# A graph layer on eight cores: the split of the distance operands moved from VectorE to GpSimd

## The chip, the cores and the metric

The kernel runs on the 8 NeuronCores of one Trainium2 chip. Each core works on 4 of the 32 graphs and nothing is exchanged between cores. The metric is the device time of the slowest core in microseconds (us). Engine names in the profile: PE is TensorE's matmul, PEld its weight load, DVE is VectorE, ACT is ScalarE, POOL is GpSimd, SP is SyncE.

## The reference

Two graph layers follow each other, each behind a layer norm and a relu and each added to its input. The part that the change touches is in the first layer: every row of `h` gets a 3-element embedding `s`, and the message passing is weighted by the squared distance between embeddings.

```python
s = x @ w_se.T + b_se                                   # 256 rows x 3
sq = jnp.sum(s * s, axis=-1)
dist = sq[:, :, None] + sq[:, None, :] - 2.0 * jnp.einsum('bnd,bmd->bnm', s, s)
A = jnp.exp(-dist) * mask
msg = jax.nn.relu(x @ w_msg.T + b_msg)
x_nmp = jnp.einsum('bnm,bmd->bnd', A, msg)
```

Around it stand a convolution over the rows (17 taps, 128 x 128 each), a GRU cell fed by the convolution and the messages, and then the second layer, an attention with a masked softmax.

## The kernel before, in words

Each engine has one instruction stream, written out by hand in the order in which it runs. Nothing is scheduled by a program; an instruction waits on semaphores, and all that stands behind it on its engine waits with it. The four graphs b = 0 to 3 form two pairs k = 0, 1. A matmul operand that must keep float32 precision is split in two parts of the rounded type fp32r (a high part, which is a cast, and a low part, which is the rest), and three products are summed. VectorE and ScalarE share these casts and subtractions.

The distance of a pair goes this way:

- TensorE's `messages(b)` leaves the embeddings in PSUM; VectorE's `emb_(b)` (L718) copies them into `emb[k]`, 128 partitions x 12 elements for the pair (4 row tiles x 3).
- `embedding(k)` (L726 to L740) builds `lr[k]`, in which each row has the high and low parts of `s` for the left and the right side of the product, and the high and low parts of the sum of squares. It has eight small instructions: two casts, a square, two subtractions, a sum of squares, a cast, a subtraction. Three semaphores cut them into groups of three, three, one and one. Its last instruction increments `lr_done`.
- TensorE's `lrT_(k)` (L1073) waits for `lr_done` and transposes `lr[k]`. ScalarE's `dist_operands(k)` (L481) copies the result into `dl` and `dr` in four instructions, and `messages_out` for graph 1 (L221) follows it. TensorE's `dist(b)` (L1082) multiplies `dl` by `dr`; for pair 0 it stands behind an explicit wait for `msg_done[1]`. Then come ScalarE's exponential, VectorE's `edge_product(b)` (L268) with the adjacency, and TensorE's `nmp(b)` (L1090).

GpSimd has little to do. After its memsets it runs `rstd1_(b)` for each graph: an addition of epsilon (L378) and a power (L384) that gives the reciprocal standard deviation, for which VectorE's `xn1_(b)` (L680) waits. `rstd1_(b)` itself waits for VectorE's `moments1(b)` (L670, L674). `gate_consts()` (L399 to L404) makes four bias vectors. `late_constants()` (L408 to L412) fills two matrices.

VectorE's order around the first split is: `xn1_(2)`, `embedding(0)`, `moments1(3)`, `sums_rest(2)`, `sums_rest(1)`, `odd_rest(0)`, `sums_rest(3)`, `xn1_(3)`, `gate_rest(2)`, `gate_rest(0)`, `edge_product(0)`. The `..._rest` ones are the low parts of weights (L311, L321, L340), each one subtraction with both inputs in SBUF. GpSimd's order is `rstd1_(0)`, `rstd1_(1)`, `rstd1_(2)`, `gate_consts()`, `rstd1_(3)`, `late_constants()`, and then `rstd2_` and `imag_` of the second layer. TensorE's order ahead of `lrT_(0)` is convolution work (L1097) for pair 0, and `hT_(3)` (L1050), which transposes what `xn1_(3)` made, comes later.

Of the kernel before, what the change touches and what calls it, by code (L numbers as in the profile page):

```python
# [7 lines left out]
P = 128  # L8
G = 2
PAIRS = B_CORE // G  # L10
NT = N // P
T = G * NT
# [13 lines left out]
S = 3  # L26
SE = D + S
SE_EVEN = SE + SE % 2
Q = 32
LR = 4 * S + 4  # L30
# [33 lines left out]
def build(nc, x, adj, adj_t, small, mid, att_in, w_taps0, w_taps1, w_taps2, w_taps3, w_gates, out):  # L64
    fp32 = mybir.dt.float32
    f32r = mybir.dt.float32r
    ALU = mybir.AluOpType
# [3 lines left out]
    with ctx:  # L71
# [6 lines left out]
        def two(name, shape, dt=fp32):  # L78
            return [sb(f"{name}{k}", shape, dt) for k in range(PAIRS)]

        def sem(name):
            return ctx.enter_context(nc.semaphore(name))

        def sems(name, count):
            return [sem(f"{name}{i}") for i in range(count)]
# [35 lines left out]
        emb, emb_sq, emb_q = two("emb", [P, T, S]), two("emb_sq", [P, T, S]), two("emb_q", [P, T, 1])  # L121
        lr = two("lr", [P, T, 2, Q])
# [35 lines left out]
        def ps_rows(n):  # L158
# [7 lines left out]
        ident_zero, ident_made, eps_made, half_made, pads_made, ones_made, dist_zero, dist_consts, dist_padded = (  # L166
            sem(n) for n in ("ident_zero", "ident_made", "eps_made", "half_made", "pads_made", "ones_made", "dist_zero",
                             "dist_consts", "dist_padded"))
# [13 lines left out]
        msg_mm, emb_done, msg_done = sem("msg_mm"), sem("emb_done"), sems("msg_done", B_CORE)  # L182
        emb_hi_done, emb_q_done, q_hi_done, lr_done, lrT_mm, lrT_done = (
            sem(n) for n in ("emb_hi_done", "emb_q_done", "q_hi_done", "lr_done", "lrT_mm", "lrT_done"))
# [188 lines left out]
        @block.gpsimd  # L373
        def _(pool):
            def rstd1_(b):
                pool.wait_ge(mv1_done, b + 1)
                pool.wait_ge(eps_made, 1)
                pool.tensor_tensor(var1[b][:, 0:NT], mv1[b][:, :, 1], eps[:, :], ALU.add).then_inc(var1_done, 1)  # L378
                pool.wait_ge(var1_done, b + 1)
                pool.wait_ge(half_made, 1)  # L380
                if b == NORMS_WITH:
                    pool.wait_ge(bn_step, 1)
                width = NT + 2 if b == NORMS_WITH else NT
                pool.tensor_tensor(rstd1[b][:, 0:width], var1[b][:, 0:width], half[:, 0:width],  # L384
                                   ALU.pow).then_inc(rstd1_done, 1)

            def rstd2_(b):
                pool.wait_ge(mv2_done, b + 1)
                pool.tensor_tensor(var2[b][:, :], mv2[b][:, :, 1], eps[:, :], ALU.add).then_inc(var2_done, 1)  # L389
                pool.wait_ge(var2_done, b + 1)  # L390
                pool.tensor_tensor(rstd2[b][:, :], var2[b][:, :], half[:, 0:NT], ALU.pow).then_inc(rstd2_done, 1)

            def imag_(b):
                pool.wait_ge(mag2_done, NT * (b + 1))
                pool.tensor_tensor(imag[b][:, :], mag2[b][:, :], half[:, 0:NT], ALU.pow).then_inc(imag_done, 1)  # L395

            def gate_consts():
                pool.wait_ge(small_loaded, 16)
                pool.tensor_tensor(gate_t[:, :], vecs[:, BI_R:BI_Z + 1], vecs[:, BH_R:BH_Z + 1],  # L399
                                   ALU.add).then_inc(gate_step, 1)  # L400
                pool.wait_ge(gate_step, 1)
                pool.tensor_scalar(gate_b[:, :], gate_t[:, :], 0.5, 0.0, ALU.mult, ALU.add)
                pool.tensor_scalar(in_b[:, :], vecs[:, BI_N:BI_N + 1], -1.0, 0.0, ALU.mult, ALU.add)
                pool.tensor_scalar(hn_b[:, :], vecs[:, BH_N:BH_N + 1], 0.5, 0.0,  # L404
                                   ALU.mult, ALU.add).then_inc(biases_made, 1)

            def late_constants():
                pool.memset(half_ident[:, :], 0.0)  # L408
                pool.memset(half_center[:, :], -0.5 / D).then_inc(late_fill, 1)
                pool.wait_ge(late_fill, 1)  # L410
                for made, on in ((half_ident, 0.5), (half_center, 0.5 - 0.5 / D)):
                    last = pool.affine_select(out=made[:, :], in_=made[:, :], compare_op=ALU.not_equal, fill=on,  # L412
                                              base=0, pattern=[[-1, P]], channel_multiplier=1)
                last.then_inc(late_consts, 1)

            def dist_pads(k):
                for side in (dl[k], dr[k]):
                    last = pool.memset(side[:, :].bitcast(fp32), 0.0)
                last.then_inc(dist_padded, 1)

            pool.memset(ident[:, :], 0.0).then_inc(ident_zero, 1)
            pool.wait_ge(ident_zero, 1)
            pool.affine_select(out=ident[:, :], in_=ident[:, :], compare_op=ALU.not_equal, fill=1.0,  # L423
                               base=0, pattern=[[-1, P]], channel_multiplier=1).then_inc(ident_made, 1)
            pool.memset(eps[:, :], LN_EPS).then_inc(eps_made, 1)
            pool.memset(half[:, :], -0.5).then_inc(half_made, 1)
            for k in range(PAIRS):
                pool.memset(c1[k][:, :, 0:N + 2:N + 1], 0.0)
                pool.memset(c1_diff[k][:, 1, :, H:H + 1], 0.0)
                for padded in (cv_hi[k], cv_lo[k]):  # L430
                    pool.memset(padded[:, :, :, 0:REACH].bitcast(fp32), 0.0)
                    last = pool.memset(padded[:, :, :, REACH + H:REACH + H + REACH].bitcast(fp32), 0.0)
            last.then_inc(pads_made, 1)
            for k in range(PAIRS):
                last = pool.memset(lr[k][:, :, :, :], 0.0)
            last.then_inc(dist_zero, 1)
            pool.wait_ge(dist_zero, 1)
            for k in range(PAIRS):
                pool.memset(lr[k][:, :, 1, LR - 4:LR - 2], -0.5)
                last = pool.memset(lr[k][:, :, 0, LR - 2:LR], -0.5)  # L440
            last.then_inc(dist_consts, 1)
            dist_pads(0)
            dist_pads(1)
            rstd1_(0)
            rstd1_(1)
            rstd1_(2)
            gate_consts()
            rstd1_(3)
            late_constants()
            rstd2_(0)  # L450
            rstd2_(1)
            imag_(0)
            rstd2_(2)
            imag_(1)
            rstd2_(3)
            imag_(2)
            imag_(3)
# [208 lines left out]
        def _(dve):  # L666
# [50 lines left out]
                dve.wait_ge(msg_mm, b + 1)  # L717
                dve.tensor_copy(emb[k][:, g * NT:(g + 1) * NT, :], ps_tiles(BANK_MSG[b])[:, :, D:SE]).then_inc(emb_done, 1)  # L718

            def embedding(k):  # L720
                dve.wait_ge(emb_done, G * (k + 1))
                dve.wait_ge(dist_consts, 1)
                emb_2 = emb[k][:, :, :].unsqueeze(2).broadcast_to([P, T, 2, S])
                left = lr[k][:, :, 0, 0:4 * S].rearrange("p t (h c s) -> p t h c s", h=2, c=2)
                right = lr[k][:, :, 1, 0:4 * S].rearrange("p t (c h s) -> p t h c s", h=2, c=2)
                dve.tensor_copy(left[:, :, 0].bitcast(f32r), emb_2)  # L726
                dve.tensor_copy(right[:, :, 0].bitcast(f32r), emb_2)
                dve.tensor_tensor(emb_sq[k][:, :, :], emb[k][:, :, :], emb[k][:, :, :], ALU.mult).then_inc(emb_hi_done, 1)
                dve.wait_ge(emb_hi_done, k + 1)
                dve.tensor_tensor(left[:, :, 1], emb_2, left[:, :, 0], ALU.subtract)  # L730
                dve.tensor_tensor(right[:, :, 1], emb_2, right[:, :, 0], ALU.subtract)
                dve.reduce_sum(emb_q[k][:, :, :], emb_sq[k][:, :, :], mybir.AxisListType.X).then_inc(emb_q_done, 1)
                dve.wait_ge(emb_q_done, k + 1)
                sides = lr[k][:, :, :, :].rearrange("p t a q -> p t (a q)")
                q_hi = sides[:, :, LR - 4:LR - 1 + Q:Q + 2]
                q_lo = sides[:, :, LR - 3:LR + Q:Q + 2]
                q_2 = emb_q[k][:, :, :].broadcast_to([P, T, 2])
                dve.tensor_copy(q_hi.bitcast(f32r), q_2).then_inc(q_hi_done, 1)
                dve.wait_ge(q_hi_done, k + 1)
                dve.tensor_tensor(q_lo, q_2, q_hi, ALU.subtract).then_inc(lr_done, 1)  # L740

            def n_lo_(b):
                dve.wait_ge(n_hi_done, b + 1)
                dve.tensor_tensor(n_lo[b][:, :], ps_cols(BANK_NMP[b]), n_hi[b][:, :].bitcast(fp32),
# [153 lines left out]
            sums_rest(dve, 0)  # L898
            tap_sums(1)
            xn1_(2)  # L900
            embedding(0)
            moments1(3)
            sums_rest(dve, 2)
            sums_rest(dve, 1)
# [24 lines left out]
            c_lo_(1)  # L929
            n_lo_(1)  # L930
            c1_lo(dve, 1)
            embedding(1)
            gated(0)
            candidate(0)
            keep_(0)
# [559 lines left out]
```

## Time and profile before

| what | value |
|---|---|
| median of 3 runs | 75.0 us |
| lowest and highest run | 74.82 and 75.24 us |
| profiled execution: span of its slowest core, core 4 | 73.1 us |
| spans of the eight cores | 72.3 to 73.1 us |
| PE busy | 64.9 us (89%), 468 instructions |
| DVE busy | 58.6 us (80%), 217 instructions |
| ACT busy | 45.1 us (62%), 130 instructions |
| POOL busy | 17.2 us (23%), 58 instructions |

The span runs from the first to the last instruction of a core. For the profiled execution the profile gives the span alone; the median of the runs lies 1.9 us above it, and that is taken here as what lies around the span in a run. In the views of the trace, a row of a timeline has its start, its length and its engine, the line of the kernel, the operation, what it writes and reads, and, in brackets, the idle time ahead of it on its engine with what ended that. Two instructions of one engine can overlap in such a view by about 0.1 us, as the next is begun before the last one's write has ended.

### The profile page before, as it was taken

To read this page: it belongs to the slowest core of one execution; us is meant where nothing else is said; L and a number is where in the kernel's file an instruction comes from. 1 tells how busy PE (TensorE), PEld (TensorE's weight loads), DVE (VectorE), ACT (ScalarE), POOL (GpSimd) and SP (SyncE) were. 2 spreads that over 40 slices of the span, in tenths; PEclk is the share of its full clock that TensorE was granted. 3 is DMA by queue.
4 is the path that set the end of the run, shared out by engine and by line. 5 is a ranking of instruction groups with operands and counts; after the bars stand their busy time and mean duration, and the time that the engine had idled before them with its cause. 6 is when DMAs were issued, how large, how long until landed. Compare 5 with 4: busy or idle time off the path is not lost.

```text
span 73.1 us, 1642 instructions; the slowest of 8 cores (72.3 to 73.1 us)
## 1 busy us (share of the span) xinstructions
PE 64.9 (89%) x468; PEld 60.3 (82%) x468; DVE 58.6 (80%) x217; ACT 45.1 (62%) x130; POOL 17.2 (23%) x58
## 2 busy tenths in 40 slices
PE   1996498999989999999999999999999999889800
PEld 1994287999879999999999999999999889658600
DVE  0163779989999999959294999897989899999950
ACT  0600399535889948256508353269839899999920
POOL 5995100192730000000000600401122643300000
PEclk9999999999999999999999999999999999999999
DMA  0998999898100000000000000000000000000223
GB/s 7 260 157 268 287 333 317 283 336 266 50 4 0 0 0 4 0 9 0 0 0 0 0 0 9 0 0 0 0 0 4 0 0 9 0 0 0 88 85 114
DMA packets 2888, 5.29 MB, mean 72 GB/s; under 512 B 320, under 2 KB 1728, under 8 KB 2880
## 3 DMA queue, kind: packets, MB, share of 16 engines
q1 hardware_dynamic: 2592, 4.99, 23.2%
q10 hardware_dynamic: 288, 0.20, 0.9%
q8 instruction: 4, 0.07, 0.4%
q14 instruction: 4, 0.03, 0.3%
HBM read 4.66 MB, written 0.52 MB: 71 GB/s over the span
## 4 chain that ended last, share of the span: by engine, by line
PE 68%; DVE 10%; DMA 7%; issue 5%; ACT 3%; POOL 1%; ACTq 1%; DVEq 1%; POOLq 0%
PE bank L1097 24%; DMA smalls<-small_dram 7%; PE bank L1041 6%; PE bank L1039 6%; PE bank L1040 6%; PE bank L1237 5%; PE bank L1090 5%; PE bank L1233 2%; PE bank L1082 2%; POOL rstd L384 1%; PE bank L1050 1%; PE bank L1056 1%; DVE msg L303 1%; DVE xn L868 1%; DVE edge L849 1%
## 5 line engine op out<-in xcount | busy, mean ns | idle before, releaser
L389 POOL TENSOR_TENSOR var<-mv,eps 128x2 f32<-128x2 f32 x4 | 0.9, 218 | 27.2 <-DVE mv L816 27.2
L1045 PE MATMUL bank<-ident 128*128 128x128 f32 x26 | 4.8, 367 | 1.5 <-POOL ident L423 1.5
L1045 PEld LDWEIGHTS bank<-ident 128*128 128x128 f32 x26 | 4.6, 279 | 1.5 <-POOL ident L423 1.5
L1258 PE MATMUL bank<-r_t,raw 128*128 128x128 f32 x32 | 5.3, 292 | 0.3 <-ACT raw L218 0.3
L1097 PE MATMUL bank<-cv_hi,c_wl 128*128 128x256 f32 x34 | 5.4, 289 | 0.0
L1097 PE MATMUL bank<-cv_hi,c_wh 128*128 128x256 f32 x34 | 5.3, 285 | 0.0
L395 POOL TENSOR_TENSOR imag<-mag,half 128x2 f32<-128x2 f32 x4 | 3.1, 775 | 8.9 <-ACT adjT L530 8.9
L1097 PE MATMUL bank<-cv_lo,c_wh 128*128 128x256 f32 x34 | 5.1, 288 | 0.0
L1258 PEld LDWEIGHTS bank<-r_t,raw 128*128 128x128 f32 x32 | 4.1, 190 | 1.1 <-ACT raw L218 0.9
L221 ACT ACTIVATE hT<-bank 128x256 f32<-128x256 f32 x4 | 1.5, 385 | 5.6 <-PE bank L1050 5.5
L1097 PEld LDWEIGHTS bank<-cv_hi,c_wl 128*128 128x128 f32 x34 | 4.6, 189 | 0.1
L1097 PEld LDWEIGHTS bank<-cv_lo,c_wh 128*128 128x128 f32 x34 | 4.5, 189 | 0.1
L1097 PEld LDWEIGHTS bank<-cv_hi,c_wh 128*128 128x128 f32 x34 | 4.6, 189 | 0.0
L1237 PE MATMUL bank<-z_t 128*128 128x256 f32 x16 | 4.3, 384 | 0.0
L1090 PE MATMUL bank<-edge,msg 128*128 128x256 f32 x16 | 4.1, 378 | 0.0
L540 ACT ACTIVATE edge<-edge,rmin 128x256 f32<-128x256 f32 x8 | 4.0, 505 | 0.0
L842 DVE SCALAR_TENSOR_TENSOR edge<-bank,imag,edge 128x256 f32<-128x256 f32 x8 | 3.6, 479 | 0.6 <-PE bank L1243 0.6
L268 DVE TENSOR_TENSOR edge<-edge,adjT 128x512 f32<-128x512 f32 x4 | 2.7, 686 | 1.6 <-ACT edge L488 1.5
L492 ACT ACTIVATE n_hi<-bank 128x256 fp32r<-128x256 f32 x4 | 1.5, 385 | 4.0 <-PE bank L1090 4.0
L1097 PE MATMUL bank<-cv_lo,c_sh 128*128 128x256 f32 x18 | 3.7, 297 | 0.3 <-DVE cv_lo L231 0.3
L670 DVE BATCH_NORM_STATS2 stat<-x_in 128x6 f32<-128x128 f32 x8 | 1.9, 280 | 2.4 <-DMA x_in<-x_dram 2.4
L1039 PE MATMUL bank<-h_hi,g_wh 128*128 128x256 f32 x12 | 3.8, 318 | 0.0
(180 smaller groups left out, 230.5 us busy)
## 6 DMA issues: line engine op xcount, KB each, us to landing
adjT<-adj_t_dram SPq DMA_DIRECT2D x2, 512.0 KB, 9.2
adj_in<-adj_dram SPq DMA_DIRECT2D x2, 512.0 KB, 11.9
raw<-w_taps_dram SPq DMA_DIRECT2D x3, 256.0 KB, 6.6
g_w<-w_gates_dram SPq DMA_DIRECT2D x1, 576.0 KB, 9.9
out_dram<-msg SPq DMA_DIRECT2D x4, 128.0 KB, 2.0
x_in<-x_dram SPq DMA_DIRECT2D x3, 128.0 KB, 6.8
raw<-w_taps_dram SPq DMA_DIRECT2D x1, 320.0 KB, 6.0
mids<-mid_dram SPq DMA_DIRECT2D x1, 196.0 KB, 4.6
```

The costliest lines, as they stand in the source:

```text
L268: eng.tensor_tensor(edge[b][:, :, :], edge[b][:, :, :], adjT[k][:, g * NT:(g + 1) * NT, :], ALU.mult).then_inc(edge_done[b], 1)
L395: pool.tensor_tensor(imag[b][:, :], mag2[b][:, :], half[:, 0:NT], ALU.pow).then_inc(imag_done, 1)
L540: act.activation(att[b][:, t, :], att[b][:, t, :], ACT.Exp, scale=-1.0, bias=rmin[b][:, t:t + 1], accum_out=rsum[b][:, t:t + 1]).then_inc( ...
L842: dve.scalar_tensor_tensor(att[b][:, t, :], ps_cols(BANK_IMAG[b]), imag[b][:, t:t + 1], att[b][:, t, :], ALU.mult, ALU.mult).then_inc(an_d ...
L1039: pe.matmul(out, w_hi, v_hi, start=start, stop=False, skip_group_check=shared)
L1040: pe.matmul(out, w_hi, v_lo, start=False, stop=False, skip_group_check=shared)
L1041: return pe.matmul(out, w_lo, v_hi, start=False, stop=stop, skip_group_check=shared)
L1045: pe.matmul(bank[:, n, 0:P], ident[:, :], ident[:, :], start=True, stop=True)
L1090: last = pe.matmul(ps_cols(BANK_NMP[b]), msg[b][:, m, :], edge[b][:, m, :], start=(m == 0), stop=(m == NT - 1))
L1097: last = pe.matmul(out, (w_lo if term == LH else w_hi)[:, m, :], (v_lo if term == HL else v_hi)[:, :, of], start=(start and n == 0), stop= ...
L1237: pe.matmul(ps_cols(BANK_SCORE[NT * b + t]), xpT[b][:, t * P:(t + 1) * P], xpT[b][:, :], start=True, stop=True).then_inc(score_mm, 1)
L1258: last = pe.matmul(bank[:, BANK_PV[NT * b + t], 0:D], probT[b][:, m, t * P:(t + 1) * P], h2b[b][:, m, :], start=(m == 0), stop=(m == NT - 1))
```

## The change

`embedding(k)` leaves VectorE's stream and is written into GpSimd's, with the same tiles and semaphores. The sum of squares, which was one reduction over 3 elements, is two additions with a semaphore between them, so it has nine instructions for a pair. `embedding(0)` stands on GpSimd between `rstd1_(2)` and `gate_consts()`, and `embedding(1)` behind `late_constants()`.

```diff
+            def embedding(k):
+                pool.wait_ge(emb_done, G * (k + 1))
+                pool.wait_ge(dist_consts, 1)
...
+                pool.tensor_copy(left[:, :, 0].bitcast(f32r), emb_2)
+                pool.tensor_copy(right[:, :, 0].bitcast(f32r), emb_2)
+                pool.tensor_tensor(emb_sq[k][:, :, :], emb[k][:, :, :], emb[k][:, :, :], ALU.mult).then_inc(emb_hi_done, 1)
+                pool.wait_ge(emb_hi_done, k + 1)
+                pool.tensor_tensor(left[:, :, 1], emb_2, left[:, :, 0], ALU.subtract)
+                pool.tensor_tensor(right[:, :, 1], emb_2, right[:, :, 0], ALU.subtract)
+                pool.tensor_tensor(emb_q[k][:, :, :], emb_sq[k][:, :, 0:1], emb_sq[k][:, :, 1:2], ALU.add).then_inc(emb_q_done, 1)
+                pool.wait_ge(emb_q_done, 2 * k + 1)
+                pool.tensor_tensor(emb_q[k][:, :, :], emb_q[k][:, :, :], emb_sq[k][:, :, 2:3], ALU.add).then_inc(emb_q_done, 1)
+                pool.wait_ge(emb_q_done, 2 * k + 2)
...
+                pool.tensor_copy(q_hi.bitcast(f32r), q_2).then_inc(q_hi_done, 1)
+                pool.wait_ge(q_hi_done, k + 1)
+                pool.tensor_tensor(q_lo, q_2, q_hi, ALU.subtract).then_inc(lr_done, 1)
+
             def late_constants():
...
             rstd1_(2)
+            embedding(0)
             gate_consts()
             rstd1_(3)
             late_constants()
+            embedding(1)
             rstd2_(0)
...
-                dve.reduce_sum(emb_q[k][:, :, :], emb_sq[k][:, :, :], mybir.AxisListType.X).then_inc(emb_q_done, 1)
-                dve.wait_ge(emb_q_done, k + 1)
...
             xn1_(2)
-            embedding(0)
             moments1(3)
...
             c1_lo(dve, 1)
-            embedding(1)
             gated(0)
```

On GpSimd, from the third `rstd1_` on, the order before was this (L378 and L384 are one `rstd1_`, L399 to L404 are `gate_consts()`):

```order
L378 TENSOR_TENSOR var<-mv,eps 128x2
L384 TENSOR_TENSOR rstd<-var,half 128x2
L399 TENSOR_TENSOR gate_t<-smalls 128x2
L402 TENSOR_SCALAR gate_b<-gate_t 128x2
L403 TENSOR_SCALAR in_b<-smalls 128x1
L404 TENSOR_SCALAR hn_b<-smalls 128x1
L378 TENSOR_TENSOR var<-mv,eps 128x2
L384 TENSOR_TENSOR rstd<-var,half 128x2
```

From the same place the order of the change is this (L413 to L429 are `embedding(0)`):

```order
L378 TENSOR_TENSOR var<-mv,eps 128x2
L384 TENSOR_TENSOR rstd<-var,half 128x2
L413 CAST lr<-emb 128x4x6
L414 CAST lr<-emb 128x4x2x3
L415 TENSOR_TENSOR emb_sq<-emb 128x12
L417 TENSOR_TENSOR lr<-emb,lr 128x4x6
L418 TENSOR_TENSOR lr<-emb,lr 128x4x2x3
L419 TENSOR_TENSOR emb_q<-emb_sq 128x4
L421 TENSOR_TENSOR emb_q<-emb_q,emb_sq 128x4
L427 CAST lr<-emb_q 128x4x2
L429 TENSOR_TENSOR lr<-emb_q,lr 128x4x2
L399 TENSOR_TENSOR gate_t<-smalls 128x2
```

Nine instructions now stand ahead of the four of `gate_consts()`, and so ahead of the fourth `rstd1_`, which comes behind those.

On VectorE, from the last sum of taps (L712) on, the order before was this (L680 is `xn1_(2)`, L726 to L740 are `embedding(0)`, L670 and L674 are `moments1(3)`):

```order
L712 TENSOR_TENSOR c_s<-raw 128x256
L680 TENSOR_SCALAR xn<-x_in,mv,rstd 128x128 x2
L726 CAST lr<-emb 128x4x6
L727 CAST lr<-emb 128x4x2x3
L728 TENSOR_TENSOR emb_sq<-emb 128x12
L730 TENSOR_TENSOR lr<-emb,lr 128x4x6
L731 TENSOR_TENSOR lr<-emb,lr 128x4x2x3
L732 TENSOR_REDUCE emb_q<-emb_sq 128x4
L738 CAST lr<-emb_q 128x4x2
L740 TENSOR_TENSOR lr<-emb_q,lr 128x4x2
L670 BN_STATS stat<-x_in 128x6 x2
L674 BN_AGGR mv<-stat 128x2 x2
```

From the same place it is this with the change, down to `xn1_(3)` and the first `gate_rest` (the lines from 691 on stand 26 or 4 lines further down than before):

```order
L738 TENSOR_TENSOR c_s<-raw 128x256
L706 TENSOR_SCALAR xn<-x_in,mv,rstd 128x128 x2
L696 BN_STATS stat<-x_in 128x6 x2
L700 BN_AGGR mv<-stat 128x2 x2
L311 TENSOR_TENSOR c_sl<-c_s,c_sh 128x256 x2
L321 TENSOR_TENSOR c_wl<-raw,c_wh 128x4x128
L311 TENSOR_TENSOR c_sl<-c_s,c_sh 128x256
L706 TENSOR_SCALAR xn<-x_in,mv,rstd 128x128 x2
L340 TENSOR_TENSOR g_wl<-g_w,g_wh 128x384 x2
```

`moments1(3)` and the four subtractions behind it follow `xn1_(2)` directly.

## Rows read from the trace of the kernel before

**Rows 1.** Windows: time from and to, length, then busy time (instructions) by engine.

```profile
12.00:18.00 6.00, 6.00 (x50) 5.88 (x51) 5.61 (x25) 3.37 (x9) 2.38 (x6) 1.00 0.95 301
...
22.00:30.00 8.00, 8.00 (x61) 7.71 (x60) 8.00 (x24) 5.85 (x15) 0.00 (x0) 1.00 0.00 1
30.00:37.00 7.00, 7.00 (x59) 6.94 (x59) 4.61 (x18) 3.57 (x8) 0.00 (x0) 1.00 0.01 2
```

**Rows 2.** Waits of PE: total us, times, longest.

```profile
PE bank L1250 <- DVE edge L842: 0.3, 1, 0.3
...
PE bank L1082 <- ACT msg L221: 0.2, 1, 0.2
```

**Rows 3.** The chain that ended last, in order of time: start, length, what.

```profile
11.76 0.14 issue
11.90 4.92 PE bank L1097 x39
...
17.17 1.08 PE bank L1097 x9
18.25 0.23 PE bank L1073 x2
```

**Rows 4.** Timeline of DVE, 14 to 21 us.

```profile
14.22 0.79 DVE L331 TENSOR_TENSOR c_wl<-raw,c_wh 128x640 fp32r<-128x640 f32 x1
14.93 0.55 DVE L311 TENSOR_TENSOR c_sl<-c_s,c_sh 128x384 fp32r<-128x384 f32 x1
...
16.60 0.21 DVE L726 CAST lr<-emb 128x24 fp32r<-128x24 f32 x1
...
17.58 0.18 DVE L740 TENSOR_TENSOR lr<-emb_q,lr 128x8 f32<-128x8 f32 x1
17.67 0.48 DVE L670 BATCH_NORM_STATS2 stat<-x_in 128x6 f32<-128x128 f32 x2
...
18.35 0.73 DVE L311 TENSOR_TENSOR c_sl<-c_s,c_sh 128x256 fp32r<-128x256 f32 x2
19.00 0.69 DVE L321 TENSOR_TENSOR c_wl<-raw,c_wh 128x512 fp32r<-128x512 f32 x1
19.60 0.42 DVE L311 TENSOR_TENSOR c_sl<-c_s,c_sh 128x256 fp32r<-128x256 f32 x1
19.93 0.60 DVE L680 TENSOR_SCALAR xn<-x_in,mv,rstd 128x128 f32<-128x128 f32 x2
```

**Rows 5.** Timeline of POOL, 14 to 21 us.

```profile
14.38 0.68 POOL L378 TENSOR_TENSOR var<-mv,eps 128x2 f32<-128x2 f32 x1 [6.81 <-DVE mv L674]
15.15 0.89 POOL L384 TENSOR_TENSOR rstd<-var,half 128x2 f32<-128x2 f32 x1
16.01 0.19 POOL L399 TENSOR_TENSOR gate_t<-smalls 128x2 f32<-128x2 f32 x1
16.29 0.19 POOL L402 TENSOR_SCALAR gate_b<-gate_t 128x2 f32<-128x2 f32 x1
16.45 0.32 POOL L403 TENSOR_SCALAR in_b<-smalls 128x1 f32<-128x1 f32 x1
...
18.52 0.28 POOL L378 TENSOR_TENSOR var<-mv,eps 128x2 f32<-128x2 f32 x1 [1.58 <-DVE mv L674]
...
20.39 0.29 POOL L412 TENSOR_SCALAR_AFFINE_SELECT half_center<-half_center 128x128 f32<-128x128 f32 x1
```

**Rows 6.** Timeline of PE: the transpose of pair 0, hT_(3), the transpose of pair 1.

```profile
18.09 0.38 PE L1073 MATMUL bank<-ident,lr 128*128 128x128 f32 x2
...
21.82 0.38 PE L1050 MATMUL bank<-ident,xn 128*128 128x128 f32 x2
...
33.09 0.38 PE L1073 MATMUL bank<-ident,lr 128*128 128x128 f32 x2
```

**Rows 7.** Timeline of DVE around the split of pair 1.

```profile
27.58 0.16 DVE L718 COPY emb<-bank 128x6 f32<-128x6 f32 x1
...
31.93 0.42 DVE L774 TENSOR_TENSOR r_t<-bank,r_t 128x256 f32<-128x256 f32 x1 [0.15 <-ACT z_t L515]
```

More of the change, by code:

```diff
@@ L405, in gate_consts @@
                                    ALU.mult, ALU.add).then_inc(biases_made, 1)
+            def embedding(k):
+                pool.wait_ge(emb_done, G * (k + 1))
+                pool.wait_ge(dist_consts, 1)
+                emb_2 = emb[k][:, :, :].unsqueeze(2).broadcast_to([P, T, 2, S])
+                left = lr[k][:, :, 0, 0:4 * S].rearrange("p t (h c s) -> p t h c s", h=2, c=2)
+                right = lr[k][:, :, 1, 0:4 * S].rearrange("p t (c h s) -> p t h c s", h=2, c=2)
+                pool.tensor_copy(left[:, :, 0].bitcast(f32r), emb_2)
[8 more added lines that the diff above has]
+                pool.wait_ge(emb_q_done, 2 * k + 2)
+                sides = lr[k][:, :, :, :].rearrange("p t a q -> p t (a q)")
+                q_hi = sides[:, :, LR - 4:LR - 1 + Q:Q + 2]
+                q_lo = sides[:, :, LR - 3:LR + Q:Q + 2]
+                q_2 = emb_q[k][:, :, :].broadcast_to([P, T, 2])
+                pool.tensor_copy(q_hi.bitcast(f32r), q_2).then_inc(q_hi_done, 1)
+                pool.wait_ge(q_hi_done, k + 1)
+                pool.tensor_tensor(q_lo, q_2, q_hi, ALU.subtract).then_inc(lr_done, 1)
             def late_constants():
@@ L718, in emb_ @@
                 dve.tensor_copy(emb[k][:, g * NT:(g + 1) * NT, :], ps_tiles(BANK_MSG[b])[:, :, D:SE]).then_inc(emb_done, 1)
[L720 to L731, printed above, removed]
-                dve.reduce_sum(emb_q[k][:, :, :], emb_sq[k][:, :, :], mybir.AxisListType.X).then_inc(emb_q_done, 1)
-                dve.wait_ge(emb_q_done, k + 1)
[L734 to L740, printed above, removed]
             def n_lo_(b):
```

## The prediction, as it was put on record

> **What bounds the kernel now.** I read the windows first, to see which engine leaves no room. TensorE is busy 6.00 of 6.00 us from 12 to 18, 8.00 of 8.00 from 22 to 30 and 7.00 of 7.00 from 30 to 37; VectorE has work for 4.61 us in the last of these [rows 1]. Then the waits of TensorE, to see who holds it up once the convolution runs: VectorE for 0.3 us, with the `edge` of the second layer, and ScalarE for 0.2 us with `msg` ahead of `dist(0)` [rows 2]. Last the chain that ended last: it runs over TensorE from 11.90 us on and goes through the transpose of `lr` for pair 0 (`lrT_(0)`), which it reaches from the convolution in front of it and not from VectorE [rows 3]. Behind that transpose stand ScalarE's four copies and the `msg` for which `dist(0)` waits [rows 2]. So two things hold for every edit here. Work taken off VectorE shortens nothing unless TensorE or that chain waited for it. Anything that makes TensorE wait at `lrT_(0)` moves all that is behind, as nothing there stands idle to take it up.
>
> **What the change removes.** On VectorE the split of pair 0 ran from 16.60 to 17.58 + 0.18 = 17.76, and what follows starts at 17.67 [rows 4]. So 17.67 - 16.60 = 1.07 us come off its stream, and about as much for pair 1 near 31 us. Who gets them? For pair 0 nobody: the work behind is `moments1(3)` and low parts of weights, for which TensorE waits nowhere [rows 2]. For pair 1 `gated(0)` and `candidate(0)` follow, and `candidate(0)` at 31.93 already stood idle for 0.15 us for ScalarE's `z_t` [rows 7], which comes from TensorE. So I count 0 for both. If that cover were gone, at most the 0.3 us of TensorE's wait for `edge` could come back.
>
> **What it adds on GpSimd for pair 0: the start.** `rstd1_(2)` ends at 15.15 + 0.89 = 16.04, and the next instruction began at 16.01 [rows 5]. `emb` of both graphs has been there since before 14 us. So the nine instructions begin at about 16.02, 0.58 us ahead of VectorE's eight. That is the head start, and it has to pay for everything below.
>
> **The price of one.** The trace has no cast and no product of two tiles on GpSimd, and no two-input operation on more than 4 elements. The nearest rows are an addition on 2 elements at 0.19 us and a scalar operation at 0.19 us as the lower bound, and 0.29 us for a select over 128 elements as the upper one for this size [rows 5]. An instruction behind one of its own that it waits for starts 16.29 - 16.01 = 0.28 us behind it, one that waits for nothing 16.45 - 16.29 = 0.16 us [rows 5]. At 4 to 24 elements these lie near the lower bound; I take 0.20 us for a free step and 0.30 for a bound one. The starts are then 16.02, 16.22, 16.42, (bound) 16.72, 16.92, 17.12, (bound) 17.42 for the second addition, and without disturbance 17.72 and 18.02 for the last two, with an end at 18.22.
>
> **The disturbance.** GpSimd's addition at 14.38 took 0.68 us instead of 0.19. It ended at 15.06, which is 0.13 us after VectorE went from one two-input subtraction (14.22) to the next (14.93) [rows 4, 5]. The one at 18.52 took 0.28 us and ended at 18.80, again some 0.12 us after the border between the two subtractions that began at 18.35, about 18.68 [rows 4, 5]. Behind `xn1_(2)`, `in_b` at 16.45 took 0.32 [rows 5]. I read this so: a small GpSimd instruction that meets a two-input VectorE instruction ends 0.13 us behind that one's border. What VectorE runs then is its old row of subtractions, earlier by 1.07 us: 17.28 (two of 256), border 17.61, then 17.93 (512 elements), 18.53 (256), and its end at 18.86; before 17.28 there are only the norm and the statistics. The second addition (17.42) then ends at 17.61 + 0.13 = 17.74, the last cast (17.82) at 18.06, and the last subtraction (18.14) falls into the long one and ends at 18.53 + 0.13 = **18.66**, against 17.76 before.
>
> The page SBUF — State Buffer of the Trainium skill, section "Practical consequences", states this as a rule: a VectorE instruction with two SBUF inputs contends with a GpSimd instruction that reads SBUF, and a lock holds the second to issue. The trace agrees (0.68 against 0.19 us). By undisturbed rows the split would end at 18.22, which costs TensorE 0.28 us; by the rule, as by the two disturbed rows, it ends at 18.66. The page GPSIMD Engine Reference, section "Elementwise — side-by-side cycle accounting", states 2.6 cycles per element for a two-input operation; at its 1.2 GHz that is an estimate of 0.05 us for 24 elements, no run here shows it, and the two 24-element subtractions would then end the chain at the same border.
>
> **What that costs on TensorE.** `lrT_(0)` began at 18.09 [rows 6]. From a VectorE result to TensorE's start the chain has 0.14 us of issue [rows 3], so before, it could have begun at 17.76 + 0.14 = 17.90; the slack is 0.19 us. Now it begins at 18.66 + 0.14 = 18.80. The stall is 18.80 - 18.09 = 0.71 us. ScalarE's four copies, `msg` and `dist(0)` hang on it one behind the other and move by the same.
>
> **What is queued behind it.** On GpSimd `gate_consts()` and `rstd1_(3)` now come behind the split. The former took 16.01 to about 16.93, the latter about 1.0 us undisturbed, and `xn1_(3)` waits for it. VectorE reaches `xn1_(3)` at 18.86, stands idle, starts at 18.66 + 0.92 + 1.0 + 0.03 = 20.61, and ends with its 0.60 us at 21.21, where it ended at 20.53 before [rows 4]. That is 0.68 us later, while TensorE is 0.71 later, so towards TensorE nothing has changed: `hT_(3)`, at 21.82 before [rows 6], has about 1.3 us left, and the weights and `edge_product(0)` behind `xn1_(3)` keep their distance. The two are coupled: whatever delays the split delays both alike. This wait costs nothing, though in a view of waits it will be the largest new one (1.7 us).
>
> **Pair 1.** `emb` is complete at 27.58 + 0.16 = 27.74 [rows 7], with the shift at 28.4. Nine instructions, each ending at the border of one of VectorE's operations of 0.33 to 0.6 us, take 3 to 4 us, until 31.4 to 32.4. TensorE wants `lr` at 33.09 + 0.7 = 33.8 [rows 6]. Hidden, with over 1 us to spare; if each took the 0.68 us of the disturbed addition and 0.08 between, it would be 6.8 us and cost 1.6.
>
> **The sum.** -0 (VectorE) + 0.71 (stall) + 0 (`xn1_(3)`) + 0 (pair 1) = +0.71 us on a span of 73.1, which makes 73.8; with the 1.9 us around it, against the median of 75.0, **75.7 us**.
>
> **The rivals.**
> 1. *The split just makes it.* The last three instructions end one border earlier (17.30, 17.74, 18.06), if the first six go at 0.16 and 0.28: then the second addition starts before 17.28. TensorE starts at 18.20, the stall is 0.11 and the time 75.1. For it: `gate_b` at 16.29 was not disturbed at all by `xn1_(2)`. Against it: `in_b` was, and 24 elements are more than 2. Chance 0.25, with all ends up to a stall of 0.37.
> 2. *GpSimd is slower than its rows.* Casts to fp32r, four-dimensional patterns or the disturbance cost more. One border late gives an end at 18.99 and a stall of 1.04; at the upper bound of 0.29 us + 0.09 for each of nine, 16.02 + 3.42 = 19.44, a stall of 1.5 and 76.5 us; and if the borders let nobody in until VectorE runs dry at 18.86 with five still to do at 0.28, it is 20.3 and 77.3. Chance 0.25 for a stall above 0.95.
> 3. *The other side: faster.* The place is TensorE's wait for `edge` in the second layer: if VectorE's 1.07 us survive its idle times after 31 us and the split makes it, that wait goes and the time is 75.0 - 0.3 = 74.7; with the idle 0.15 us at `candidate(0)` too, 74.55. It decides only if the stall is under 0.1 us and VectorE's backlog, not its partners, sets `candidate(0)`. That idle time speaks against it. Chance 0.05.
> 4. *The wait at `xn1_(3)` reaches TensorE.* It needs over 1.3 us on top of the shift at `hT_(3)`, which the coupling excludes unless `rstd1_(3)` itself takes three times its time. Counted under 2.
>
> **How the numbers follow.** My forecast (stall of 0.4 to 0.95 us, 75.4 to 75.95) has 0.45, the first rival 0.25, the second 0.25, the third 0.05. A measurement of this kernel tells about 0.5%, 0.38 us, from no change. So faster 0.05, same 0.25, slower 0.70. The range leaves out the third rival and the far end of the second: with a little for the spread of the runs, 74.9 to 76.9.
>
> **What would show it.** In the trace after: `lrT_(0)` begins at about 18.8 behind a wait of TensorE for GpSimd of about 0.7 us; L429 ends near 18.66 and its last three instructions are longer than 0.25 us each; VectorE idles about 1.7 us for `rstd` ahead of `xn1_(3)`, and TensorE does not idle at `hT_(3)`; `lrT_(1)` has no wait. Wrong would be: no wait at `lrT_(0)`; a wait of TensorE at `lrT_(1)` or `hT_(3)`; or single GpSimd instructions above 0.4 us where VectorE runs nothing with two inputs.

## The result, and the profile after

The changed kernel takes 75.81 us in the median of 4 runs (75.75 to 76.54), the one before 75.0 (74.82 to 75.24, also 4 runs). The ratio is 1.0124 with a 95% interval of 1.0063 to 1.0184: slower by 0.8 us where 0.7 was forecast. Some runs of these kernels are slower than the rest, with a lower granted clock on a core or more; the medians in this document hold all runs, and the ratios leave the slow ones out. The span of the profiled execution is 73.8 us on its slowest core, core 5, against 73.1 before.

That core reached this stretch 0.14 to 0.15 us later than the one shown of before (the disturbed addition of `rstd1_(2)` starts at 14.53, not 14.38 [rows 5]). So 0.14 us is to be taken from each time below before it is set beside a time of before.

First GpSimd from `rstd1_(2)` to `rstd1_(3)` in the timeline (start, length, engine, line, operation); L413 to L429 are the split of pair 0.

```profile
14.53 0.68 POOL L378 TENSOR_TENSOR var<-mv,eps 128x2 f32<-128x2 f32 x1 [6.80 <-DVE mv L700]
15.29 0.89 POOL L384 TENSOR_TENSOR rstd<-var,half 128x2 f32<-128x2 f32 x1
16.14 0.20 POOL L413 CAST lr<-emb 128x24 fp32r<-128x24 f32 x1
16.28 0.20 POOL L414 CAST lr<-emb 128x24 fp32r<-128x24 f32 x1
16.44 0.20 POOL L415 TENSOR_TENSOR emb_sq<-emb 128x12 f32<-128x12 f32 x1
16.72 0.23 POOL L417 TENSOR_TENSOR lr<-emb,lr 128x24 f32<-128x24 f32 x1
16.91 0.24 POOL L418 TENSOR_TENSOR lr<-emb,lr 128x24 f32<-128x24 f32 x1
17.10 0.20 POOL L419 TENSOR_TENSOR emb_q<-emb_sq 128x4 f32<-128x4 f32 x1
17.38 0.48 POOL L421 TENSOR_TENSOR emb_q<-emb_q,emb_sq 128x4 f32<-128x4 f32 x1
17.93 0.27 POOL L427 CAST lr<-emb_q 128x8 fp32r<-128x8 f32 x1
18.28 0.53 POOL L429 TENSOR_TENSOR lr<-emb_q,lr 128x8 f32<-128x8 f32 x1
18.77 0.37 POOL L399 TENSOR_TENSOR gate_t<-smalls 128x2 f32<-128x2 f32 x1
...
19.96 0.70 POOL L384 TENSOR_TENSOR rstd<-var,half 128x2 f32<-128x2 f32 x1
```

The same stretch on VectorE:

```profile
17.25 0.25 DVE L700 BATCH_NORM_AGGREGATE mv<-stat 128x2 f32<-128x6 f32 x2
17.41 0.73 DVE L311 TENSOR_TENSOR c_sl<-c_s,c_sh 128x256 fp32r<-128x256 f32 x2
18.06 0.68 DVE L321 TENSOR_TENSOR c_wl<-raw,c_wh 128x512 fp32r<-128x512 f32 x1
18.67 0.42 DVE L311 TENSOR_TENSOR c_sl<-c_s,c_sh 128x256 fp32r<-128x256 f32 x1
20.69 0.60 DVE L706 TENSOR_SCALAR xn<-x_in,mv,rstd 128x128 f32<-128x128 f32 x2 [1.61 <-POOL rstd L384]
```

Read the two together. As long as VectorE runs `xn1_(2)` and the statistics (until 17.41), the first six of the nine take 0.20 to 0.24 us. From 17.41 on, VectorE runs subtractions with two inputs in SBUF, and each of the last three GpSimd instructions ends 0.12 to 0.14 us behind a border of these, that is the moment at which VectorE goes from one to the next: L421 at 17.86 behind the border at about 17.74, L427 at 18.20 behind 18.06, L429 at 18.81 behind 18.67. The split ends at 18.81, which is 18.67 on the scale of before, where VectorE had it ready at 17.76 [rows 4].

Then TensorE's timeline, from the convolution ahead of the transpose (L1075) to the first distance product and `hT_(3)` (L1052), and its waits (us in total, times, longest).

```profile
17.88 0.52 PE L1099 MATMUL bank<-cv_hi,c_sl 128*128 128x256 f32 x3
18.87 0.44 PE L1075 MATMUL bank<-ident,lr 128*128 128x128 f32 x2 [0.47 <-POOL lr L429]
...
21.34 0.51 PE L1084 MATMUL bank<-dr,dl 128*128 128x256 f32 x2
...
22.64 0.38 PE L1052 MATMUL bank<-ident,xn 128*128 128x128 f32 x2
```

```profile
PE bank L1052 <- DVE xn L706: 1.7, 2, 1.0
...
PE bank L1075 <- POOL lr L429: 0.5, 1, 0.5
PE bank L1252 <- DVE edge L846: 0.3, 1, 0.3
PE bank L1260 <- ACT raw L218: 0.3, 1, 0.3
PE bank L1099 <- DVE cv_lo L231: 0.3, 1, 0.3
```

One wait is new, that for `lr`. (The 1.7 us for `xn` lie ahead of 9 us, where the kernel before has 1.6.) The view says 0.47 us, counted from the modelled end of the last matmul. By starts, three convolution matmuls take 0.36 us (17.73 to 18.09 in the kernel before), so the transpose was due at 17.88 + 0.36 = 18.24 and came at 18.87: 0.63 us late. The first distance product comes 21.34 - 0.14 - 20.51 = 0.69 us later than before, and at `hT_(3)` the shift is 22.64 - 0.14 - 21.82 = 0.68 us [rows 6]. From 22 us on TensorE has no gap again, so the shift goes through to the end:

```profile
22.00:30.00 8.00, 8.00 (x61) 7.72 (x60) 7.90 (x22) 6.67 (x17) 1.30 (x7) 1.00 0.01 2
30.00:37.00 7.00, 7.00 (x61) 6.95 (x60) 3.94 (x10) 3.48 (x8) 1.15 (x5) 1.00 0.01 2
```

These are the windows that answer to [rows 1]. VectorE's busy time from 30 to 37 fell from 4.61 to 3.94 us, and TensorE got no faster by it: from `hT_(3)` to the transpose of pair 1 it took 33.92 - 22.64 = 11.28 us, and 33.09 - 21.82 = 11.27 before [rows 6]. The transpose of pair 1 stands at 33.92, with no wait. These are the first, the longest and the last instruction of pair 1's split, and that transpose:

```profile
28.63 0.25 POOL L413 CAST lr<-emb 128x24 fp32r<-128x24 f32 x1 [6.62 <-DVE emb L744]
...
29.60 0.42 POOL L418 TENSOR_TENSOR lr<-emb,lr 128x24 f32<-128x24 f32 x1
...
31.03 0.34 POOL L429 TENSOR_TENSOR lr<-emb_q,lr 128x8 f32<-128x8 f32 x1
...
33.92 0.38 PE L1075 MATMUL bank<-ident,lr 128*128 128x128 f32 x2
```

### The profile page after: what moved, and what is told of

It is laid out like the page before. It is cut to its first block, busy times and chain, and to the rows that moved or that the text cites. A ratio compares the mean times of both kernels' runs of the same rounds, so it can differ in the third digit from the quotient of the medians.

```text
span 73.8 us, 1644 instructions; the slowest of 8 cores (72.9 to 73.8 us)
## 1 busy us (share of the span) xinstructions
PE 65.2 (88%) x468; PEld 60.4 (82%) x468; DVE 57.1 (77%) x201; ACT 45.0 (61%) x130; POOL 22.1 (30%) x76
## 4 chain that ended last, share of the span: by engine, by line
PE 58%; issue 13%; DVE 8%; DMA 7%; POOL 7%; ACT 2%; ACTq 1%; DVEq 0%; POOLq 0%
PE bank L1099 16%; DMA smalls<-small_dram 7%; PE bank L1043 6%; PE bank L1041 6%; PE bank L1042 6%; PE bank L1239 5%; PE bank L1092 5%; POOL rstd L384 3%; PE bank L1235 2%; PE bank L1084 2%; DVE xn L872 1%; DVE msg L303 1%; DVE edge L853 1%; PE bank L1260 1%; ACT dr L507 1%
## 5 line engine op out<-in xcount | busy, mean ns | idle before, releaser
L706 DVE TENSOR_SCALAR xn<-x_in,mv,rstd 128x128 f32<-128x128 f32 x8 | 2.4, 343 | 2.6 <-POOL rstd L384 2.6
```

## The experiments

They were timed in two groups, each beside runs of the kernel before, whose median was 75.12 us in the first group (the first four) and 74.99 in the second. Each ratio is to the kernel before of its own group.

**Which pair costs.** `pair0_only` keeps pair 0's split on GpSimd and gives pair 1's back to VectorE; `pair1_only` is the reverse.

```diff
             late_constants()
-            embedding(1)
...
             c1_lo(dve, 1)
+            embedding(1)
```

That is `pair0_only` against the changed kernel. `pair1_only` against the kernel before:

```diff
             late_constants()
+            embedding(1)
...
             c1_lo(dve, 1)
-            embedding(1)
```

> Only pair 0's split runs on GpSimd; pair 1's is back on VectorE with its one reduction. Theory (all of the loss is TensorE's wait for `lr` at the transpose of pair 0): the same time as the changed kernel, 75.7 to 75.9 us, with the same wait of about 0.5 us at that transpose. Rival (pair 1 on GpSimd disturbs VectorE and costs a part): about 75.4 us.

> Only pair 1's split runs on GpSimd; pair 0's stays on VectorE. Theory: no change, 75.0 us, as TensorE reaches that transpose over 1 us after the split has ended and VectorE's freed 1 us falls into idle time. Rival (pair 1 costs): 75.3 to 75.5 us. Rival (VectorE's freed time is worth something): 74.6 to 74.7 us.

`pair0_only` took 75.75 us, a ratio of 1.0132 (1.0088 to 1.0175) to the kernel before; `pair1_only` took 75.21, a ratio of 1.0006 (0.997 to 1.0042). So the loss is pair 0's, as far as the intervals tell, and VectorE's freed microsecond at pair 1 is worth nothing that can be measured. In `pair0_only` the wait at the transpose (L1097 in that file) is the same:

```profile
18.57 0.44 PE L1097 MATMUL bank<-ident,lr 128*128 128x128 f32 x2 [0.47 <-POOL lr L429]
```

**Does VectorE's new wait count?** `norm_first` puts `rstd1_(3)` ahead of `gate_consts()` on GpSimd.

```diff
             embedding(0)
-            gate_consts()
             rstd1_(3)
+            gate_consts()
```

> The changed kernel with GpSimd's fourth normalisation ahead of the gate biases, so VectorE's idle time ahead of the fourth normalised tile shrinks from 1.6 to about 0.9 us. Theory: no change against the changed kernel, 75.8 us, as that wait is hidden. Rival (the wait at the fourth tile reaches TensorE): 75.1 to 75.4 us.

It took 76.12 us, 1.0121 (1.0064 to 1.0179): no faster than the change. VectorE's idle time ahead of `xn1_(3)` fell from 1.61 to 0.87 us, and nothing came of it. Seven of the eight cores show TensorE's wait for `lr`; on the eighth, core 0, TensorE came to the transpose later by itself. The rows are those of core 1.

```profile
PE bank L1075 <- POOL lr L429: 0.5, 1, 0.5
```

```profile
19.55 0.60 DVE L706 TENSOR_SCALAR xn<-x_in,mv,rstd 128x128 f32<-128x128 f32 x2 [0.87 <-POOL rstd L384]
```

**Is it the neighbour or the instruction?** `quiet` is `norm_first` with one more wait, which keeps VectorE's subtractions back until the split has ended.

```diff
             xn1_(2)
             moments1(3)
+            dve.wait_ge(lr_done, 1)
             sums_rest(dve, 2)
```

> As the kernel with the normalisation first, and in addition VectorE starts none of its two-input subtractions until pair 0's split has ended, so it idles while GpSimd works on the last three instructions. Theory (a GpSimd instruction is held until the border of VectorE's running two-input one): the last three GpSimd instructions take about 0.2 us each instead of 0.48, 0.27 and 0.53, the split ends 0.5 to 0.6 us earlier, TensorE's wait at the transpose falls below 0.15 us, and the time is 75.1 to 75.3 us although VectorE works less. Rival (those instructions are slow in themselves): the same lengths and the same wait, and 75.8 us or more.

The last instructions of the split on GpSimd and the one that follows (core 3, where this stretch stands 0.41 us later than in the kernel before), VectorE's first subtraction behind them, and TensorE's transpose (L1076 in this file):

```profile
17.36 0.21 POOL L419 TENSOR_TENSOR emb_q<-emb_sq 128x4 f32<-128x4 f32 x1
17.65 0.20 POOL L421 TENSOR_TENSOR emb_q<-emb_q,emb_sq 128x4 f32<-128x4 f32 x1
17.91 0.20 POOL L427 CAST lr<-emb_q 128x8 fp32r<-128x8 f32 x1
18.19 0.21 POOL L429 TENSOR_TENSOR lr<-emb_q,lr 128x8 f32<-128x8 f32 x1
18.36 0.20 POOL L378 TENSOR_TENSOR var<-mv,eps 128x2 f32<-128x2 f32 x1
```

```profile
18.44 0.76 DVE L311 TENSOR_TENSOR c_sl<-c_s,c_sh 128x256 fp32r<-128x256 f32 x2 [0.68 <-POOL lr L429]
```

```profile
18.49 0.40 PE L1076 MATMUL bank<-ident,lr 128*128 128x128 f32 x2
```

The same three instructions (L421, L427, L429) take 0.20, 0.20 and 0.21 us in place of 0.48, 0.27 and 0.53. The split ends at 18.40 - 0.41 = 17.99 on the scale of before, 0.68 us earlier than in the change, and the transpose, at 18.49 - 0.41 = 18.08 where it was at 18.09 before, has no wait for it. The time is 75.2 us, a ratio of 1.0 (0.9974 to 1.0026). An engine was told to do nothing for 0.68 us, and the kernel got back all that it had lost, within the interval. The rival is out.

**Is it only TensorE's arrival?** If the price is that TensorE comes to `lrT_(0)` before `lr` is there, then it goes when TensorE comes later. One new order on TensorE was given to both kernels: `late_transpose_before` and `late_transpose_after`.

```diff
-            lrT_(0)
             conv2_common(0, 3, HL)
             conv2_even(0, 0, HL)
+            lrT_(0)
             messages(2)
             conv1(2)
+            conv2_odd(0, 0, LH)
+            conv2_common(0, 1, HH)
             pe.wait_ge(msg_done[1], 1)
             dist(0)
-            conv2_odd(0, 0, LH)
+            conv2_common(0, 2, LH)
             dist(1)
-            conv2_common(0, 1, HH)
+            conv2_common(0, 1, LH)
             pe.wait_ge(ed_done, 1)
             hT_(3)
-            conv2_common(0, 2, LH)
-            conv2_common(0, 1, LH)
             conv2_common(0, 3, LH)
```

> The kernel before with another order on TensorE: seven convolution matmuls move ahead of pair 0's transpose, and six from behind the first distance product move ahead of it. The transpose is then reached about 0.84 us later, at 18.93, whoever made `lr`. Theory: ScalarE's copies and `msg` end at about 21.35, TensorE waits there, and the kernel is slower than before by some 0.1 to 0.5 us (75.1 to 75.5), since convolution matmuls that used to stand behind the fourth transpose no longer cover that one.

> The changed kernel with that same order on TensorE. The split ends at about 18.66, ahead of the transpose at 18.93. Theory (only TensorE's arrival ahead of the split's end costs): no wait for GpSimd's `lr` and the same time as the kernel before with this order, within 0.2 us. Rival (GpSimd's split costs elsewhere too): slower than that one by 0.6 us or more, as the two kernels without the new order.

With the split on VectorE it took 75.82 us, a ratio of 1.0108 (1.0064 to 1.0152), with the split on GpSimd 75.71 us, 1.01 (1.006 to 1.014). The difference between the two places has gone. TensorE of the second, around the transpose, the first distance product and the convolution's first layer for graph 3 (L1058):

```profile
18.94 0.38 PE L1075 MATMUL bank<-ident,lr 128*128 128x128 f32 x2
...
21.36 0.51 PE L1084 MATMUL bank<-dr,dl 128*128 128x256 f32 x2 [0.31 <-ACT msg L221]
...
23.56 0.67 PE L1058 MATMUL bank<-hT,smalls 128*128 128x256 f32 x2 [0.33 <-ACT hT L221]
```

There is no wait for `lr`, and two waits for ScalarE stand in its place, which both kernels of this pair have. I had put the order's own price at 0.1 to 0.5 us, and it was 0.8: moving the transpose 0.84 us back only moves the chain behind it. So the loss can't be hidden by the order of TensorE in this way.

**Can TensorE's wait for `msg` be had back?** `small_before` is the kernel before with `conv2_common(0, 1, HH)` ahead of `dist(0)`, where TensorE waits 0.2 us [rows 2], and `conv2_common(0, 2, LH)` in its old place; `small_quiet` is `quiet` with the same.

```diff
+            conv2_common(0, 1, HH)
             pe.wait_ge(msg_done[1], 1)
             dist(0)
             conv2_odd(0, 0, LH)
             dist(1)
-            conv2_common(0, 1, HH)
+            conv2_common(0, 2, LH)
             pe.wait_ge(ed_done, 1)
             hT_(3)
-            conv2_common(0, 2, LH)
```

> The kernel before with one small move on TensorE: two convolution matmuls (0.24 us) stand ahead of the first distance product, to fill the 0.2 us in which it waits for `msg`, and two others take their old place. Expected: that wait goes, and the time is 74.8 us; if the fourth transpose then lacks cover ahead of the convolution's first layer, 75.0.

> The quiet kernel (both splits on GpSimd, VectorE's two-input subtractions held back until pair 0's split has ended, the fourth normalisation first) with the same small move on TensorE. Expected: the same as the kernel before with that move, 74.8 to 75.0 us; if GpSimd's split costs anything more, 75.2.

75.09 us each, 1.0001 (0.9972 to 1.003) and 1.001 (0.9974 to 1.0045): nothing gained, so no kernel of this study beats the one before. The wait for `msg` did go, and came back further on. In `small_before`:

```profile
21.60 0.72 PE L1097 MATMUL bank<-cv_hi,c_sl 128*128 128x256 f32 x4
22.41 0.67 PE L1056 MATMUL bank<-hT,smalls 128*128 128x256 f32 x2
```

Four matmuls of 0.12 us from 21.60 end their turn at 22.08, and the next starts at 22.41, 0.33 us later (0.09 in the kernel before, with six matmuls there), as `hT_(3)` now has two matmuls less behind it to cover ScalarE's copy. That is the case my expectation gave with "if".

## Why the prediction was right, point by point

- **What bounds the kernel.** Shown. Both pairs were taken off VectorE's stream, and neither bought time (`pair1_only` 1.0006, `quiet` 1.0), and a stall of TensorE of 0.63 us went through to the end.
- **The start and the price of one.** The split began at 16.00 on the old scale (forecast 16.02). I took 0.20 us for a free step and 0.30 for a bound one; measured are 0.14 to 0.19 and 0.28. So the second addition began at 17.24 and not at 17.42.
- **The disturbance.** The mechanism held and carries the result, but that the split's end was hit to 0.01 us, 18.67 against 18.66, is in part luck. One part of my picture was wrong. I had written under the first rival that the last three instructions make it if the second addition starts before 17.28. It did start before VectorE's subtraction, at 17.38 against 17.41, and was held all the same: it took 0.48 us instead of 0.20. With the steps as measured, that condition was met and would have given the first rival's 75.1 us. The steps taken too long and the condition set too loosely cancelled, as both lead to the same border. The condition of that rival, not only its chance, was mis-stated. `quiet` narrows it for an addition: L378, the first instruction of `rstd1_(3)`, starts 0.08 us ahead of VectorE's subtractions on all eight cores and takes 0.20 us, and VectorE's pair takes 0.76 us where the change has 0.73. So an addition that starts 0.03 us ahead was held, and one that starts 0.08 us ahead was not. The last section has operations that do not keep to this.
- **`in_b`.** I read its 0.32 us beside `xn1_(2)` [rows 5] as the same disturbance, and as a reason against the first rival. The casts and the square of the change ran beside `xn1_(2)` too and took 0.20 us each. So that row did not bear on the split; what stretched `in_b` stays open.
- **The rule.** The page SBUF — State Buffer of the Trainium skill, section "Who interferes with whom", has a two-input VectorE instruction and a reading GpSimd instruction contend. The runs agree: 0.53 us beside subtractions against 0.21 us with VectorE idle, and 0.20 to 0.24 us beside the norm and the statistics, which read one tile. By that page the second to issue is the one held. The start times bear this out for the addition 0.08 us ahead in `quiet`, and not for the one 0.03 us ahead in the change, which was held; there the measurement decides, if the start of a record is taken for the issue.
- **The stall.** Forecast 0.71 us, measured 0.63. The term that was too large is the step from the last result to TensorE's start: I took 0.14 us from a hand-over of VectorE [rows 3], and here L429 ends at 18.81 and the transpose starts at 18.87, 0.06 us later (0.05 to 0.06 on all eight cores). So the slack was 18.09 - 17.76 - 0.06 = 0.27 us and not 0.19, and 0.91 us more on the split less 0.27 make 0.64. At the first distance product the shift is 0.69 us; the two transposes took 0.44 us in place of 0.38, which would account for the rest. The span moved by 0.7 us and the median by 0.8.
- **Undisturbed, it would have been free.** I put the undisturbed end at 18.22 and its cost at 0.28 us. `quiet` shows 17.99 and no wait. The end was put too late by 0.23 us, nearly all of it from the steps, and with the hand-over of 0.06 us the cost is nothing: 18.05 against 18.09.
- **`xn1_(3)`.** VectorE stood idle for 1.61 us (forecast 1.7) and the tile ended at 21.29 - 0.14 = 21.15 (21.21). `norm_first` cut the wait by 0.74 us without effect. Hidden, as forecast.
- **Pair 1.** The nine instructions took 28.63 to 31.37, which is 2.74 us where I had 3 to 4, and TensorE came 2.5 us later. Mis-sized on the safe side: I had each of the nine end at a border, and four of them took 0.34 to 0.42 us, the other five 0.20 to 0.26.

## What to carry to other kernels

Before a small chain is moved to GpSimd, lay it beside what VectorE will run at that moment, not beside what it ran before: here, taking the chain off VectorE pulled VectorE's two-input work under it, and each of its last three links then ended at VectorE's next border. Count the slack of the engine that waits for the chain's last result (here 0.27 us for a result of GpSimd) against the sum of these. Do not count on the work taken off the other engine: here nobody waited for it, and it bought nothing. A wait in a view is the price of a change only if it stands on the engine that is full; the 1.6 us one here was free and the 0.5 us one cost all.

## What the runs showed of the hardware

- A GpSimd instruction is not always let in at a border. In `quiet` a scalar operation on one element per partition took 1.23 us beside two subtractions of 384 elements that ran back to back; it ended 0.05 us behind the second one, though it had started 0.16 us ahead of the first. All eight cores show this. In the changed kernel a select over 128 x 128 took 0.60 us beside the same two, where it took 0.29 in the kernel before [rows 5], and VectorE's pair 1.21 us against 1.02 in `quiet` and 1.11 before. So there both lost time. Those are core 5's; the select ahead of it, which starts about 0.1 us before VectorE's pair, took 0.34 us on six cores of the same execution and 1.28 us on the other two (cores 1 and 7), where the pair took 1.02. What decides between these isn't settled by these runs.

```profile
20.40 1.23 POOL L404 TENSOR_SCALAR hn_b<-smalls 128x1 f32<-128x1 f32 x1
```

```profile
20.56 1.02 DVE L340 TENSOR_TENSOR g_wl<-g_w,g_wh 128x384 fp32r<-128x384 f32 x2
```

```profile
21.41 0.60 POOL L436 TENSOR_SCALAR_AFFINE_SELECT half_center<-half_center 128x128 f32<-128x128 f32 x1
```

```profile
21.21 1.21 DVE L340 TENSOR_TENSOR g_wl<-g_w,g_wh 128x384 fp32r<-128x384 f32 x2
```

```profile
20.81 1.28 POOL L436 TENSOR_SCALAR_AFFINE_SELECT half_ident<-half_ident 128x128 f32<-128x128 f32 x1
```

The first two are of `quiet` (core 3), the next two of the changed kernel (core 5), and the last of its core 1.

- Size hardly matters at this scale. Undisturbed casts of 8 (`quiet`) and of 24 elements took 0.20 us on GpSimd, two-input operations of 4 elements 0.20 and of 24 elements 0.23 to 0.24.
